# Two waits of TensorE moved to the head of each routed tile, in an attention and mixture-of-experts kernel

**Profile.** The page is one execution under the profiler, slowest core; times in us unless marked ns, Lnnn a source line. Parts: engine busy times, 40 slices in busy tenths (PEclk is TensorE's granted clock), DMA queues, the critical chain, the costliest instruction groups (busy, mean ns, idle before and its releaser), DMA issues.

```text
span 654.9 us, 15461 instructions
## 1 busy us (share of the span) xinstructions
PE 594.7 (91%) x3719; PEld 401.6 (61%) x3720; DVE 317.8 (49%) x1148; ACT 334.4 (51%) x770; POOL 371.8 (57%) x490
## 2 busy tenths in 40 slices
PE   3789999999998687799999999999999999999970
PEld 2345666666565342786777777777777777777750
DVE  4667777777777564542333333333333333333320
ACT  4587777777778655124443434434434434344330
POOL 6224666666666737523555565555565555655562
PEclk9989999999999979899999999999999999999995
DMA  3445666666666637434556555565555556563206
GB/s 106 126 131 162 208 208 208 204 212 212 217 221 232 219 125 265 156 105 100 96 103 102 96 98 101 99 103 102 98 102 97 98 98 101 99 106 68 55 11 128
DMA packets 76906, 88.03 MB, mean 134 GB/s; under 512 B 19280, under 2 KB 67152, under 8 KB 76624
## 3 DMA queue, kind: packets, MB, share of 16 engines
q1 hardware_dynamic: 53520, 57.27, 29.5%
q0 software_dynamic: 23360, 30.46, 24.7%
HBM read 47.81 MB, written 46.14 MB: 143 GB/s over the span
## 4 chain that ended last, share of the span: by engine, by line
PE 83%; ACT 4%; DVE 3%; DMA 3%; issue 2%; POOL 2%; SPq 0%; POOLq 0%; DVEq 0%; ACTq 0%
PE ps L710 26%; PE ps L787 9%; PE ps L789 8%; PE ps L733 6%; PE ps L939 5%; PE ps L778 4%; PE ps L697 4%; PE ps L742 3%; PE ps L859 3%; PE ps L819 3%; PE ps L689 3%; PE ps L854 2%; PE ps L826 2%; ACT pr_or_xT_sg L572 2%; PE ps L903 1%
## 5 line engine op out<-in xcount | busy, mean ns | idle before, releaser
L710 PE MATMUL ps<-wgu_s,pr_or_xT_sg 128*128 x512 | 184.9, 484 | 0.0
L487 POOL DMA_INDIRECT out<-qT_or_xg_yy,ixa x64 | 99.4, 1554 | 91.5 <-ACT qT_or_xg_yy L661 58.6
L1020 DVE TENSOR_TENSOR at_n2T_or_h<-pr_or_xT_sg,ps 128x176 f32<-128x176 f32 x128 | 43.4, 339 | 204.5 <-ACT pr_or_xT_sg L553 204.5
L487 POOL DMA_INDIRECT acc<-qT_or_xg_yy,ixa x64 | 99.4, 1553 | 64.6 <-ACT qT_or_xg_yy L661 46.1
L710 PEld LDWEIGHTS ps<-wgu_s,pr_or_xT_sg 128*128 128x128 f32 x512 | 86.8, 189 | 43.8 <-issue 0.2
L661 ACT ACTIVATE qT_or_xg_yy<-ps,wj 128x256 f32<-128x256 f32 x128 | 60.7, 474 | 100.8 <-PE ps L789 90.0
L1100 DVE TENSOR_REDUCE nm<-ps 128x4 f32<-128x512 f32 x128 | 87.3, 685 | 35.2 <-PE ps L819 34.6
L572 ACT ACTIVATE pr_or_xT_sg<-ps 128x512 f32<-128x512 f32 x128 | 75.0, 598 | 36.6 <-PE ps L859 35.6
L553 ACT ACTIVATE pr_or_xT_sg<-ps 128x176 f32<-128x176 f32 x128 | 40.6, 318 | 100.8 <-PE ps L710 100.8
L787 PE MATMUL ps<-wdn_s,n_rem_or_hT 128*128 x256 | 76.6, 381 | 0.6 <-ACT n_rem_or_hT L669 0.6
L789 PE MATMUL ps<-wdn_s,n_rem_or_hT 128*128 x256 | 76.1, 379 | 0.0
(11 more groups left out here) (158 smaller groups left out, 870.4 us busy)
## 6 DMA issues: line engine op xcount, KB each, us to landing
qT_or_xg_yy<-slot_rows SPq DMA_DIRECT2D x128, 146.0 KB, 2.4
wgu_s<-wgu SPq DMA_DIRECT2D x16, 704.0 KB
wdn_s<-wdn SPq DMA_DIRECT2D x32, 256.0 KB
slot_rows<-ones SPq DMA_DIRECT2D x32, 128.0 KB
xq<-x SPq DMA_DIRECT2D x16, 128.0 KB
xr<-x SPq DMA_DIRECT2D x16, 128.0 KB, 2.2
out<-x SPq DMA_DIRECT2D x16, 128.0 KB, 1.7
n_transposed<-at_n2T_or_h SPq DMA_DIRECT2D x16, 128.0 KB
```

Source lines behind the costliest of these rows:

```text
L487: g.indirect_dma_start(acc_d[r % 2], bass.IndirectOffsetOnAxis(ap=ixa[:, r:r + 1], axis=0), yy[:, r % 4, :], None, bounds_check=T - 1, oob ...
L710: last = t.matmul(ps[:, GB + w, 0:GU], x[:, c * P:(c + 1) * P], wgu_s[:, bass.ds(e, 1), c, :].rearrange("p a f -> p (a f)"), start=(c == 0 ...
```

**Old kernel.**

| what | value |
|---|---|
| time, median of 3 runs | 657.46 us (656.25 to 658.07) |
| the profiled execution's own time / its span | 656.74 us / 654.9 us |
| mean granted TensorE clock over the span | 0.975 |
| TensorE matmuls busy over the span | 594.7 us (91%) |
| VectorE busy | 317.8 us (49%) |
| ScalarE busy | 334.4 us (51%) |
| GpSimd busy | 371.8 us (57%) |
| TensorE in the chain that ended last | 83% |

**Task.**

```python
x = x + xattn(layernorm(x), ctx, ctx)
x2d = layernorm(x).reshape(2048, 256)
scores = softmax(x2d @ wg_router.T)              # 32 experts
topk_w, topk_idx = top_k(scores, 6)              # normalised; 768 rows at most for one expert
g = einsum('ecd,edf->ecf', xe, w_gate)           # xe: the rows of each expert, f = 176
u = einsum('ecd,edf->ecf', xe, w_up)
ye = einsum('ecf,efd->ecd', silu(g) * u, w_down)
y = sum(y_tok * topk_w)                          # y_tok: each token's 6 rows of ye
x = x + y + (silu(x2d @ ws_gate) * (x2d @ ws_up)) @ ws_down
```

**Modification.** The wait for the gathered rows leaves x_transpose, and the wait for the copied x leaves gate_up. In a tile both stand now in front of h_transpose: the wait for the copy of tile i+1, then for the rows of tile i+2, then h_transpose's own wait for the gated product of tile i. Nothing else in the tile moves. Ahead of the first tile the same waits stand in front of the calls as they did in them, only the rows of tile 1 are waited for before the first gate_up.

```diff
+            def rows_in(i, m, r):
+                pe.wait_ge(g_in[r % 4], 32 * m + 16 * (r // 4 + 1))
+
             def x_transpose(i, m, r):
-                pe.wait_ge(g_in[r % 4], 32 * m + 16 * (r // 4 + 1))
                 for c in range(2):
...
             def gate_up(i, m, r, e):
                 w = r % 2
                 x = xT[:, w, :]
-                pe.wait_ge(sig["xT_ready"], i + 1)
                 for c in range(2):
...
                 if r == 0:
                     expert[0] = expert_of(i)
+                if nx:
+                    pe.wait_ge(sig["xT_ready"], nx[0] + 1)
+                if nx2:
+                    rows_in(*nx2)
                 h_transpose(i, m, r)
                 if nx:
                     gate_up(*nx, expert[1])
...
             pe.wait_ge(sig["hs_a"], B)
+            rows_in(0, 0, 0)
             x_transpose(0, 0, 0)
             late_down(B - 1)
             pe.wait_ge(sig["hs_b"], B)
             expert[0] = expert_of(0)
+            pe.wait_ge(sig["xT_ready"], 1)
+            rows_in(1, 0, 1)
             gate_up(0, 0, 0, expert[0])
             x_transpose(1, 0, 1)
```

**Outcome.** Change in run time: +2.4%.

| | before | changed |
|---|---|---|
| time, median of 6 runs | 656.96 us (653.38 to 658.54) | 676.71 us (667.91 to 678.82) |
| ratio, 95% interval | | 1.0242 (1.0182 to 1.0302) |
| profiled execution, time / span | 656.74 / 654.9 us | 678.59 / 676.8 us |
| granted TensorE clock, mean | 0.975 | 0.977 |
| TensorE matmuls busy | 594.7 us (91%) | 604.6 us (89%) |

The kernel is slower by 16 us by the ratio and by 20 us by the medians. The last row of the table is taken from the starts of the gated product in the two traces. It is 18.6 us longer, over 127 steps from one tile to the next.

A forecast was written before the change was run, and what follows sets the result against it. The prediction took TensorE and an equally long loop through x_copy to bound the routed tile; signal and h_transpose would add 0.20 to 0.30 us, 0.24 over 126 tiles being 30 us, giving 688 us (673 to 697).

The forecast's parts named there:

- The copied x comes just in time: Routed tile: gate_up, silu, gated product, x_copy and the next gate_up sum to 2.63 of 2.64 us; behind h_transpose, x_copy costs nothing.
- a second limit of the same length: Routed tiles: beside TensorE, busy in 60 of 60 us by modelled ends, the loop through x_copy limits the tile equally.
- The signal from the copy to h_transpose: Between x_copy's end and h_transpose's weight load: the semaphore's way adds some 0.05 to 0.10 us a tile.
- From its load to gate_up's load pass 0.34 us, and this now stands inside the loop: Between h_transpose's and gate_up's weight loads: h_transpose adds 0.25 to 0.34 us to the loop in each tile.
- TensorE does stand idle: After the down products and x_transpose, before the next copy: TensorE idle for about the added 0.20 to 0.30 us a tile.
- The wait for the rows should be met long before: Ahead of h_transpose: rows of tile i+2 are loaded four tiles ahead, so their wait should be met long before.
- The way to the other side: TensorE's queue: gate_up's wait held nothing, one stop saves 0.03 us a tile, about 653 us; faster by over 0.3%: 0.04.

**Why the prediction was right in its direction and too large in its size.**

The prediction was 688 us (673 to 697), slower. The medians of six runs are 656.96 before and 676.71 after, and the ratio is 1.0242 (1.0182 to 1.0302), which is 16 us, or 672.9 us by the ratio, just under the range, while the median lies inside it. So the direction held, but the loss is some 16 to 20 us instead of 30.

**The main cause.** Before the change one loop sets each routed tile: gate_up, silu, gated product, x_copy, gate_up, 2.64 us. The change puts the wait for x_copy in front of h_transpose, so h_transpose, which had run while the copy did, now runs behind it, inside the loop. With that wait alone at the head, all tiles take 2.74 us, and the 127 steps of the routed stage 11.6 us more. Nearly all of the rest stands in three of eight tiles.
**"The copied x comes just in time", a loop that sums to 2.63 us. Right, and more so than it was said.** The prediction called the loop "a second limit of the same length" beside a TensorE that is busy in 60 of 60 us. It is the only one of the two. With half of x_copy left out the kernel before took 2.51 us a tile and 642.32 us (ratio 0.9765, 0.9672 to 0.9859), and TensorE, with 58 more matmul records in 280 us, counted as busy in exactly as many, 280. The Trainium skill, "Perfetto Trace Analysis", section "Tensor Engine Instruction (MATMUL, LD_WEIGHTS)", says that the end of a TensorE instruction is estimated by the profiler and not observed; the traces agree with that, 280 of 280 us at both rates.

**The signal from the copy to h_transpose, 0.05 to 0.10 us. Right where the wait stands on the matmul itself:** in the trace of the changed kernel 404.39 to 404.45 is 0.06 us. In 42 tiles it is 0.21 or more, by the two instructions above.

**"From its load to gate_up's load pass 0.34 us, and this now stands inside the loop". This step failed.** The 0.34 us between the two loads in the kernel before were no cost of h_transpose. gate_up's load was itself waiting there, for the copy that ended at 403.71: that is the very wait the change was about, and it was counted a second time, as work. The tile just ahead in the same trace of the kernel before shows it (start us, us, engine, line):

```profile
400.64 0.42 DVE L979 COPY pr_or_xT_sg<-ps 128x256 f32<-128x256 f32 x1
400.78 0.28 PEld L778 LDWEIGHTS ps<-idf,at_n2T_or_h 128*128 128x128 f32 x2
...
401.20 0.89 PEld L710 LDWEIGHTS ps<-wgu_s,pr_or_xT_sg 128*128 128x128 f32 x4
```

There the two loads (L778 and L710) stand 0.42 us apart and not 0.34, while gate_up's load again follows the end of the copy (401.06) by 0.14 us.

With the wait gone from that place the two loads stand 0.17 us apart in the changed kernel (404.45 and 404.62). The sum should have been 0.06 for the signal, 0.17 for h_transpose, less 0.13 that lay between copy and gate_up before: 0.10 us a tile, where 0.24 were forecast. The traces show 2.737 against 2.646 us, which is 0.09, or 12 us over 127 steps in place of 30. TensorE does stand idle, as was said, but for 2.4 of 60 us, about 0.11 us a tile.

**"The wait for the rows should be met long before". Right about the rows, but the wait brought a term that the sum left out.** With the rows' wait alone at the head the time was the same (657.19 against 656.83 us, ratio 1.0013, 0.9973 to 1.0054), so no rows came late. But the wait is more than its semaphore. In three of eight tiles its threshold is computed on TensorE's own queue, in order, and the semaphore instruction for the gated product follows it. Behind the wait that is met last the two are exposed: 0.16 us in 42 tiles, near 7 us. This term went the other way and hid part of the first error; with the copy's wait alone at the head the kernel took 670.78 us, below the range. So it is luck, two errors that oppose each other, that the median of the changed kernel fell inside it.

**The way to the other side,** that the wait in front of gate_up held nothing and a single stop at the head saves time (653 us), is refuted: that wait held gate_up in every tile, and neither variant with one wait at the head was faster. The waits did not merge into fewer instructions either; the changed kernel has 128 more, one for each tile. The Trainium skill, "Perfetto Trace Analysis", section "Identifying Dependency Chains", says that an instruction which waits on several engines may get extra semaphore instructions in front of it; the trace agrees, with 100 of them ahead of h_transpose between 320 and 600 us, where the kernel before has none. That they cost little ahead of the late wait is seen where the copy's wait alone is moved: it has the 128 as well, and its load still starts 0.05 to 0.06 us behind the copy.

**Left open.** The tile lengths of each kernel come from one traced execution. Whole executions of one kernel moved by 4 to 12 us, and the untouched first stage alone ended anywhere between 291 and 301 us, so the split into 12 and 6 us rests on the traces. How the 0.16 us divide between the register operation and the semaphore instruction was not tried.

**What to carry to other kernels.**

When a wait moves in front of work, ask what that work was hidden behind: the loss is the length of the work that now follows the late event, plus the signal, less the gap that was there. Take that length from a place where nothing waits inside it; an interval between two starts that ends in the wait under study counts the wait as work. Of several waits that must stand together, put the one that is met last at the end, and any register arithmetic for the others ahead of it. Then look at the instruction list, as the semaphore instructions need not stand where the source has the waits.

**What the runs showed of the hardware that was not expected.**

- A register operation of 46 ns and a semaphore instruction of 51 ns behind a satisfied wait held up the next weight load by about 0.15 us: the load stood 0.21 us behind the copy instead of 0.06, and the tile grew from 2.74 to 2.90 us. With both ahead of the late wait the whole stage was only 0.6 us longer than with the copy's wait alone at the head (348.21 against 347.65 us).
- In the kernel before, the copy's wait stood on a register operation of gate_up, and the load followed the copy's end by 0.13 to 0.14 us; where the same wait stood on the matmul itself, it followed by 0.05 to 0.06.
- TensorE at 2.4 GHz counted as busy in 280 of 280 us at 2.64 us a tile, and again at 2.51. Only the counts of records (1272 and 1330) told the two rates apart.
- x_copy of 128 of 256 columns took 0.28 us against 0.42, two thirds of the time for half of the work.
